# Tiled attention, and the rotation's sine term from a DMA that exchanges rows, in a vision-transformer block

## The edit

K and Q are projected once each, each into its own bank of PSUM. VectorE multiplies the projection by the sine table and by the cosine table. SyncE copies the sine product from SBUF to SBUF with two DMAs, the even rows to the odd rows and the odd to the even, and GpSimd adds the result to the cosine product, one slot later than before. The sign of the sine table is exchanged. Scores, logits, weighing and the softmax's denominator run as matmuls of 64 by 64 tiles, in two phases that use the two diagonals of the array; K and V are kept without zeros, so their high and low halves take one instruction each where they took two (K) and four (V). The order of the work within a slot is changed on all engines.

```diff
+            def halves(phase):
+                for i in range(GI // 2):
+                    for e in range(2):
+                        yield i, e, e ^ phase
+            def rows(part, width=TAB):
+                return slice(TAB * part, TAB * part + width)
+            def image(b):
+                return slice(b * N, b * N + N)
+            def keyed(i, h):
+                return slice((h * GI // 2 + i) * N, (h * GI // 2 + i) * N + N)
...
-                    for swapped in range(2):
-                        if side == Q:
-                            pe.wait_ge(term_done[swapped], n + 1)
-                        elif not (known(g) and n == 0):
-                            pe.wait_ge(term_done[2 + swapped], n)
-                        at = ((1 - side) * PAIRS + j) * D
-                        hi, lo = wqk_hi[:, swapped, at:at + D], wqk_lo[:, swapped, at:at + D]
-                        to = images(psum[:, BANK_QK[swapped], :], WIDE)
-                        pe.matmul(to, hi, x_hi[odd][:, :, 0:WIDE], start=True, stop=False)
-                        pe.matmul(to, hi, x_lo[odd][:, :, 0:WIDE], start=False, stop=False)
-                        pe.matmul(to, lo, x_hi[odd][:, :, 0:WIDE], start=False, stop=True).then_inc(proj_done, 1)
+                    if not (known(g) and n == 0):
+                        pe.wait_ge(term_done[2 * side + COS], n)
+                    at = ((1 - side) * PAIRS + j) * D
+                    hi, lo = wqk_hi[:, at:at + D], wqk_lo[:, at:at + D]
+                    to = images(psum[:, BANK_QK[side], :], WIDE)
+                    pe.matmul(to, hi, x_hi[odd][:, :, 0:WIDE], start=True, stop=False)
+                    pe.matmul(to, hi, x_lo[odd][:, :, 0:WIDE], start=False, stop=False)
+                    if side == K and exists(before(g, j, 3)):
+                        weigh_inputs(*before(g, j, 3))
+                    if side == Q:
+                        halves_done(g, j)
+                        if exists(before(g, j, 1)):
+                            scores_inputs(*before(g, j, 1))
+                    pe.matmul(to, lo, x_hi[odd][:, :, 0:WIDE], start=False, stop=True).then_inc(proj_done, 1)
...
+                def scores_inputs(g, j):
+                    n = PAIRS * g + j
+                    pe.wait_ge(qk_hi_done, 2 * n + 2)
                     pe.wait_ge(v_lo_done, min(n + 3, V_ITEMS) if known(g) else n + 3)
...
+                def scores(g, j, phase):
+                    for i, e, h in halves(phase):
+                        b = 2 * i + e
+                        mm = pe.matmul(psum[rows(e, N), BANK_SCORES, keyed(i, h)], q_hi[rows(h), j, image(b)],
+                                       k_hi[rows(h), j, image(b)], start=True, stop=True)
+                    mm.then_inc((scores_half, scores_done)[phase], 1)
+                def maxima(g, j):
+                    n = PAIRS * g + j
+                    pe.wait_ge(low_k_done, n + 1)
+                    pe.wait_ge(low_q_done, n + 1)
                     pe.wait_ge(neg_done, n + 1)
-                    pe.wait_ge(low_k_done, 2 * n + 2)
...
                     pe.matmul(psum[:, LG, 0:T], heads_r[:, :], neg_max[:, j % 2, :], start=True, stop=False)
...
+                def logits(g, j, phase):
+                    n = PAIRS * g + j
+                    for i, e, h in halves(phase):
+                        b = 2 * i + e
+                        to = psum[rows(e, N), LG, keyed(i, h)]
+                        pe.matmul(to, k_hi[rows(h), j, image(b)], q_hi[rows(h), j, image(b)], start=False, stop=False)
+                        pe.matmul(to, k_hi[rows(h), j, image(b)], q_lo[rows(h), j, image(b)], start=False, stop=False)
+                        mm = pe.matmul(to, k_lo[rows(h), j, image(b)], q_hi[rows(h), j, image(b)], start=False,
+                                       stop=(phase == 1 and i == GI // 2 - 1))
...
+                def weigh_inputs(g, j):
                     n = PAIRS * g + j
...
+                def weigh(g, j, odd, phase):
+                    n = PAIRS * g + j
+                    half = GI // 2 * N
+                    for e in range(2):
+                        h = e ^ phase
+                        for part, p in enumerate((prob_hi, prob_lo)):
+                            mm = pe.matmul(psum[rows(h), DEN, e * half:e * half + half], headrows[rows(e, N), rows(e)],
+                                           p[rows(e, N), j % 2, h * half:h * half + half], start=(part == 0), stop=(part == 1))
+                    if phase == 1:
+                        mm.then_inc(den_done, 1)
+                    for i, e, h in halves(phase):
+                        to = psum[rows(h), OUT, (e * GI // 2 + i) * N:(e * GI // 2 + i) * N + N]
+                        values_of = slice(j * D + HD * h, j * D + HD * h + HD)
+                        pe.matmul(to, v_hi[odd][rows(e, N), i, values_of], prob_hi[rows(e, N), j % 2, keyed(i, h)], start=True, stop=False)
+                        pe.matmul(to, v_hi[odd][rows(e, N), i, values_of], prob_lo[rows(e, N), j % 2, keyed(i, h)], start=False, stop=False)
+                        mm = pe.matmul(to, v_lo[odd][rows(e, N), i, values_of], prob_hi[rows(e, N), j % 2, keyed(i, h)], start=False, stop=True)
+                    mm.then_inc((weigh_half, pv_done)[phase], 1)
...
+                def halves_done(g, j):
+                    if exists(before(g, j, 2)):
+                        pe.wait_ge(logits_half, PAIRS * g + j - 1)
+                    if exists(before(g, j, 3)):
+                        pe.wait_ge(weigh_half, PAIRS * g + j - 2)
                 def slot(g, j, odd):
                     out_proj = j == 3 and exists(g - 1) and not (known(g) and g > LAST)
-                    if exists(g):
-                        project(g, j, odd, K)
+                    first, second, third = before(g, j, 1), before(g, j, 2), before(g, j, 3)
+                    odd3 = odd if j >= 3 else 1 - odd
                     if out_proj:
                         project_out(g - 1, 0)
                     if exists(g) and exists(v_item(g, j, odd)):
                         values(*v_item(g, j, odd))
                     if out_proj:
                         project_out(g - 1, 1)
-                    if exists(before(g, j, 2)):
-                        logits(*before(g, j, 2))
+                    if exists(second):
+                        maxima(*second)
+                        logits(*second, 0)
                     if out_proj:
                         project_out(g - 1, 2)
                     if exists(g):
-                        project(g, j, odd, Q)
+                        project(g, j, odd, K)
+                    else:
+                        if exists(third):
+                            weigh_inputs(*third)
+                        pe.ldweights(headrows[:, :], tile_position=(0, 0))
+                    if exists(third):
+                        weigh(*third, odd3, 0)
                     if j == 1 and exists(g - 3):
                         spread(g - 3, 1)
-                    if exists(before(g, j, 3)):
-                        weigh(*before(g, j, 3), odd if j >= 3 else 1 - odd)
-                    if exists(before(g, j, 1)):
-                        scores(*before(g, j, 1))
+                    if exists(g):
+                        project(g, j, odd, Q)
+                    else:
+                        halves_done(g, j)
+                        if exists(first):
+                            scores_inputs(*first)
+                        pe.ldweights(headrows[:, :], tile_position=(0, 0))
+                    if exists(first):
+                        scores(*first, 0)
+                    if exists(second):
+                        logits(*second, 1)
+                    if exists(third):
+                        weigh(*third, odd3, 1)
+                    if exists(first):
+                        pe.wait_ge(scores_half, PAIRS * g + j)
+                        pe.ldweights(headrows[:, :], tile_position=(0, 0))
+                        scores(*first, 1)
                     if out_proj:
...
...
-                        dve.wait_ge(proj_done, 4 * n + i + 1)
-                        if not (known(g) and n == 0):
-                            dve.wait_ge(rope_done, 2 * n - 1 + side)
-                        nc.vector.tensor_tensor(images(term[:, i, :]), images(psum[:, BANK_QK[i % 2], :], WIDE)[:, :, 0:N], table,
-                                                ALU.mult).then_inc(term_done[i], 1)
+                    dve.wait_ge(proj_done, 2 * n + side + 1)
+                    if not (known(g) and n == 0):
+                        dve.wait_ge(rope_done, 2 * n - 1 + side)
+                    for part, table in ((SIN, sin), (COS, cos)):
+                        nc.vector.tensor_tensor(images(term[:, 2 * side + part, :]), images(psum[:, BANK_QK[side], :], WIDE)[:, :, 0:N], table,
+                                                ALU.mult).then_inc(term_done[2 * side + part], 1)
...
```

(122 more changed lines are left out.)

33 lines of the change are left out of this document (8 added, 25 removed).

## The computation

```python
def apply_rope(x):
    freqs = jnp.arange(n)[:, None] * inv_freq[None, :]
    freqs = jnp.repeat(freqs, 2, axis=-1)
    cos, sin = (jnp.cos(freqs), jnp.sin(freqs))
    x1 = x[..., ::2]
    x2 = x[..., 1::2]
    rot = jnp.stack((-x2, x1), axis=-1).reshape(x.shape)
    return x * cos + rot * sin
...
qkv = rms_norm(x, gamma) @ w_qkv            # 128 -> 3 * 512
q = apply_rope(q)
k = apply_rope(k)
attn = softmax(einsum('bhnd,bhmd->bhnm', q, k) * scale)
out = einsum('bhnm,bhmd->bhnd', attn, v)    # heads joined, then @ w_out
```

## Where the time went without the edit

| | before |
|---|---|
| time, median of 3 runs | 677.32 us (675.92 to 680.05) |
| span of the profiled execution | 675.4 us |
| PE busy | 607.7 us (90%) |
| PEld busy | 467.3 us (69%) |
| DVE busy | 538.3 us (80%) |
| ACT busy | 486.0 us (72%) |
| POOL busy | 498.2 us (74%) |
| mean granted TensorE clock | 0.972 of full speed |

### Its profile

The page is one execution under the profiler, slowest core; times in us unless marked ns, Lnnn a source line. Parts: engine busy times, 40 slices in busy tenths (PEclk is TensorE's granted clock), DMA queues, the critical chain, the costliest instruction groups (busy, mean ns, idle before and its releaser), DMA issues. The chain is left out here.

```text
span 675.4 us, 14545 instructions
## 1 busy us (share of the span) xinstructions
PE 607.7 (90%) x4358; PEld 467.3 (69%) x4390; DVE 538.3 (80%) x882; ACT 486.0 (72%) x820; POOL 498.2 (74%) x471
## 2 busy tenths in 40 slices
PE   2599966899889898998987899999999999999997
PEld 1255535777777777777755678787878878787885
DVE  4332225798888888888866999999999999999996
ACT  0055654677767777677756688888888888888895
POOL 6231113998778787787833789898989999898996
PEclk9699986999999999999997999999999999999999
DMA  8877800000000000000003000000000000000000
GB/s 200 227 195 209 218 22 1 1 2 2 1 2 2 1 1 0 0 0 1 3 2 124 0 2 13 0 13 1 12 0 0 12 0 12 0 12 0 12 1 12
DMA packets 9219, 22.29 MB, mean 33 GB/s; under 512 B 1276, under 2 KB 2428, under 8 KB 9180
## 3 DMA queue, kind: packets, MB, share of 16 engines
q1 hardware_dynamic: 7776, 18.80, 10.2%
q10 hardware_dynamic: 1404, 2.98, 1.8%
HBM read 20.17 MB, written 1.61 MB: 32 GB/s over the span
## 5 line engine op out<-in xcount | busy, mean ns | idle before, releaser
L1275 POOL TENSOR_TENSOR hidden<-act_out 128x392 f32<-128x392 f32 x256 | 276.1, 1096 | 49.6 <-ACT act_out L1233 43.7
L1233 ACT ACTIVATE act_out<-scaled,vec 128x784 f32<-128x784 f32 x256 | 237.7, 946 | 47.6 <-POOL hidden L1275 24.0
L1170 DVE TENSOR_TENSOR scaled<-psum,scales 128x784 f32<-128x784 f32 x256 | 243.6, 969 | 14.8 <-PE psum L1106 9.3
L1125 PE MATMUL psum<-hidden,w_sb 128*128 128x392 f32 x384 | 157.0, 491 | 0.0
L1104 PE MATMUL psum<-f_hi,w_hi 128*128 (+1 forms) x256 | 144.4, 564 | 2.8 <-DVE f_lo L1161 2.2
L1106 PE MATMUL psum<-f_hi,w_lo 128*128 (+1 forms) x256 | 87.8, 343 | 0.0
L1105 PE MATMUL psum<-f_lo,w_hi 128*128 (+1 forms) x256 | 87.6, 342 | 0.0
L884 DVE TENSOR_TENSOR term<-psum,const 128x392 f32<-128x392 f32 x128 | 68.1, 563 | 19.8 <-PE psum L601 18.6
L1125 PEld LDWEIGHTS psum<-hidden,w_sb 128*128 128x128 f32 x384 | 70.3, 188 | 0.8
L1104 PEld LDWEIGHTS psum<-f_hi,w_hi 128*128 128x128 f32 x256 | 48.9, 191 | 30.0 <-DVE f_lo L1161 2.3
L1105 PEld LDWEIGHTS psum<-f_lo,w_hi 128*128 128x128 f32 x256 | 49.1, 192 | 25.8
(11 more groups left out here) (157 smaller groups left out, 1220.8 us busy)
## 6 DMA issues: line engine op xcount, KB each, us to landing
patch<-in_patches SPq DMA_DIRECT2D x28, 367.5 KB, 4.3
shifts<-in_shifted_w SPq DMA_DIRECT2D x4, 600.0 KB, 12.8
scales<-in_w SPq DMA_DIRECT2D x8, 256.0 KB, 4.7
w_sb<-in_w SPq DMA_DIRECT2D x8, 256.0 KB, 5.6
out<-result SPq DMA_DIRECT2D x8, 196.0 KB, 1.9
patch<-in_patches ACTq DMA_DIRECT2D x4, 367.5 KB, 13.3
scales<-in_w_qkv ACTq DMA_DIRECT2D x1, 768.0 KB, 24.8
const<-in_consts ACTq DMA_DIRECT2D x1, 329.5 KB, 21.4
```

The source lines that it names most:

```text
L1125: pe.matmul(to, w2_sb[:, c, :], hidden[:, c % HIDDEN, :], start=(c == 0), stop=False).then_inc(down_done, 1)
L1170: nc.vector.tensor_tensor(scaled[:, c % DEPTH, :].rearrange("p (i t) -> p i t", i=2), psum[:, c % DEPTH, 0:T].unsqueeze(1).broadcast_to([1 ...
L1233: nc.scalar.activation(act_out[:, c % DEPTH, :], scaled[:, c % DEPTH, :], ACT.Gelu, bias=vec[:, V_B1 + c:V_B1 + c + 1]).then_inc(gelu_done, 1)
L1275: nc.gpsimd.tensor_tensor(hidden[:, c % HIDDEN, :], act_out[:, c % DEPTH, 0:T], act_out[:, c % DEPTH, T:2 * T], ALU.add).then_inc(hidden_d ...
```

## Forecast, written ahead of the run

TensorE's stream plus its 0.7 us wait was taken to set the 7.5 us attention slot; -1.15 - 0.7 + 0.7, about -1.1 us a slot, over some 32 slots gave -35 us: 642 us, range 622 to 664.

## Measured

The edit cost 3.1% of the run time.

| | before | after |
|---|---|---|
| time, median | 677.47 us (675.92 to 680.05, 4 runs) | 698.57 us (694.04 to 704.07, 4 runs) |
| ratio, 95% interval | | 1.031 (1.025 to 1.037): slower |
| profiled execution: time, span | none, 675.4 us | 700.58 us, 698.7 us |
| DVE busy | 538.3 us (80%) | 490.0 us (70%) |
| ACT busy | 486.0 us (72%) | 437.5 us (63%) |

"Before" was run again beside each set of experiments: 678.46 us (676.92 to 681.98) beside the first four, 679.56 us (676.49 to 681.74) beside the last two.

A forecast was written before the change was run, and what follows sets the result against it.

The forecast's parts named there:

- TensorE's wait for the low half of the values: Attention slot, before the scores: TensorE idles 0.7 us a slot for VectorE's subtraction; most of this was to go.
- 0.7 us of new idle time: Slot's opening: value projection and maxima come without the K projection that covered row maximum and negation; 0.7 us a slot added.
- The projection: TensorE's attention slot: six of twelve projection matmuls go, their weight loads 0.19 us each, saving 1.15 us a slot.
- I count them as even: Logits and weighing: twice the matmuls, but on quarters of the array and in pairs, so no change in time.
- the low half of the values, subtracted in one piece: VectorE's attention slot: four pieces of 0.42 us become one of an estimated 0.7 us, saving 1.0 us.
- The DMA that exchanges the rows: Between Q projections: 2.5 us for two halves, in a loop of about 5 us with hand-overs, under the slot.
- the strongest case for slower: Attention: each swap lands in 5 us, the loop grows to about 8 us, kernel about 693 us; slower overall given 0.08.

The follow-up runs named there:

- the first four: Each against the kernel after: exponentials ahead of the router's copies, 674.42 us; 8 redundant matmuls, 692.74 us; no DMA, 689.86 us; TensorE's loop written out, 695.29 us.
- the last two: The kernel after with exponentials moved ahead and TensorE's loop written out, 669.36 us; that kernel with the second projection back instead of the DMA, 698.76 us.

## Afterwards

### Why the prediction was wrong

It forecast 642 us, faster, and the kernel took 698.57 us, slower by 21 us. The main cause is an order of work on ScalarE that the prediction did not follow through. In one slot of four (a slot is the work on one pair of heads of one group of images), the exponentials of the softmax stand behind a copy that waits for TensorE's last matmul of the slot before. TensorE waits 1.2 us for them and 0.5 us more for what follows from them, and its clock then often falls to half. With these few instructions moved ahead of the copy, and nothing else, the kernel took 674.42 us instead of 698.57; in the traces, 18 of the 23 us between the two lie where the edit acts.

- The step that failed was the price of the new waiting. The prediction took 0.7 us a slot out (TensorE's wait for the low half of the values) and put "0.7 us of new idle time" in, both at their own length, so that they cancelled. The amount came out nearly so, by luck: TensorE idled 0.68 us a slot before and 0.78 us after. But of the 0.7 us, charged for the row maximum and its negation, those cost 0.15 us a slot. The rest came mostly from the turn of TensorE's loop (3.7 us in 19 slots) and from ScalarE's new slot (6.8 us), where the copy of the router's scales and a square come first in the second slot of a group. Read from the diff: the copy waits for the matmul that spreads the scales, which TensorE issues last in the slot before; the exponentials behind the copy gate the matmul of the maxima, which TensorE now issues nearly first.
- The sum had no term for the clock. Before, all slots of the attention from 120 us on ran at 1.00, so a slot was priced at full clock whatever happened to TensorE's gaps. After, 95 us of the span ran at half clock against 38. With 8 redundant matmuls put into each such gap, the wait on ScalarE left as it was, the kernel took 692.74 us, 6 us less, and the slots with the wait 8.95 us; they take 7.15 without the wait and 10.4 to 11.4 with the wait and the fall. The wait is thus 1.8 us and the half clock 1.5 to 2.4 us, and up to 0.8 us more in the next slot. The Trainium skill, page "TensorE: Matmul & The Clock Gate", section "A second HAM failure mode: psum-queue depth-cycling", tells of short idle stretches between groups of matmuls after which the clock swings between half and full. This trace agrees, with 6.25 of 8 us busy ahead of a fall to 0.51; but the kernel before, with a wait of 1.6 us and 6.37 of 8 us busy, stayed at 1.00.
- The turn of TensorE's loop costs 3.7 us of standing and a slot of 13.0 us; with the loop written out it is 7.1 us. With the order and the loop both mended the kernel took 669.36 us. The prediction did not look for this.
- The projection was mis-sized a little: forecast 1.15 us a slot, measured 0.92 (putting the second projection back into the mended kernel cost 29.4 us in 32 slots).
- The 64 by 64 tiles were mis-sized a lot: "I count them as even" was wrong. With the second projection put back into the mended kernel, and so with only tiles and new order as the difference, it was 19.2 us slower than before at the same mean clock. The tiled groups of matmuls take 2.38 us a slot against 2.03, and the whole-array matmuls between them 0.5 us more; less waiting gives part of it back. This is why even the mended kernel gains 10 us and not 35.
- What held: the low half of the values, subtracted in one piece, takes 0.69 us (0.7 estimated), and TensorE's wait for it is gone. The DMA that exchanges the rows lands in 2.0 us (2.5 taken) and is hidden in the steady slots. Without any DMA the kernel took 689.86 us, still 11 us slower than before, so the DMA, which the strongest case for slower rested on, is not the main thing that made it slower.

What stays open: the share of the DMA beyond the 2.3 us that it adds ahead of the first row maximum, since the run without it also had fewer falls of the clock; why one and the same gap is followed by a fall in some slots and not in others; and why the kernel before, which idled as much and as long, had no fall in these slots. Its matmuls are mostly of the whole array, and no run separates that from the order of the waits.

### What to carry to other kernels

When a change reorders engines that run as a software pipeline, walk each engine's new slot for the one instruction that waits for the end of the bottleneck engine's slot before: all that stands behind it is late, and moving it took no extra work here and gave back 24 us. Do not take a wait of TensorE at its length alone: here 1.8 us of waiting brought up to 3.2 us more through the clock, and in the kernel before a wait of 1.6 us brought none, so read the granted clock of your own trace. Small tiles are not free because they pair up: count their starts, and the changes between tiles and the whole array, at 0.1 to 0.14 us each.

### What the runs showed of the hardware that was not expected

- TensorE busy 6.25 of 8 us was followed by half clock in the kernel after. The same gap in the run without DMA was followed by a fall in slots 12 and 16 and by none in slots 24 and 28, and the kernel before, at 6.37 of 8 us with a single gap of 1.6 us, never fell there. With ScalarE's order mended, one fall came behind 6.93 of 8 us busy.
- The first slots of the attention can run at either clock with the same instructions: slot 2 took 8.88 us at 0.65 in the kernel after and 6.45 us at 0.99 with ScalarE's later slots reordered, where nothing in slot 2 differs.
- Added work can shorten a kernel: 48 redundant matmuls took 6 us off, and the slots that they stand in kept the full clock.
- TensorE stood 3.7 us at the turn of a loop of eight slots of small matmuls, waiting for no other engine; the kernel before, with fewer matmuls in the same loop, shows no such stand. Writing the loop out removed it.
